# Attention layer of a graph and transformer kernel: the values are projected ahead of the queries and keys, and the first head's scores and shifts are made inside the stage of the queries and keys

## The chip, the cores and the metric

The kernel runs on one core of one Trainium2 chip. The metric is the device time of one execution in microseconds (us), lower is better. The core has an engine for matrix products (TensorE, PE in the rows; its loads of the stationary operand stand apart as PEld), one for vectors (VectorE, DVE), one for activations and copies (ScalarE, ACT), one for general work (GpSimd, POOL), and SyncE (SP), which issues the transfers between main memory (DRAM in the code) and the on-chip memory. Each engine runs its own list of instructions in order; they meet through semaphores, on which an instruction can wait.

## The reference, cut to what matters

The program is a relational graph convolution, a small expert layer, a graph attention network and last an attention layer with twelve heads over 1250 tokens. Only the last one is touched:

```
logits = x_flat @ W_gate.T + b_gate
...
qkv = qkv_base + sparse_out.reshape(b, s, 3 * d)
qkv = qkv.reshape(b, s, 3, H, head_dim).transpose(2, 0, 3, 1, 4)
q, k, v = (qkv[0], qkv[1], qkv[2])
attn = jax.nn.softmax(jnp.einsum('bhqd,bhkd->bhqk', q, k) * scale, axis=-1)
out = jnp.einsum('bhqk,bhkd->bhqd', attn, v)
out = out.transpose(0, 2, 1, 3).reshape(b, s, d)
return out @ W_proj.T + b_proj
```

Here d is 768, the heads are 64 wide, and x has 1250 rows, which the kernel treats as 10 tiles of 128 tokens (1280 with padding).

## The kernel before, in words

The program is a row of phases. A phase opens its own buffers and semaphores, runs one list of instructions on each engine, and ends with all engines meeting; nothing of the next phase starts before.

The attention layer's phases around the change are, in this order: the features are turned and split into two parts (`attn_f0`, `attn_f1`, a high and a low part of each number); `queries_keys_phase` (names begin with `qk_`); `project_phase` with the name `values`; `attention_phase` (names begin with `attn_`).

**Queries and keys.** There are 12 jobs `j` of 128 output columns each: in the kernel before, six for the queries, then six for the keys. A job's weights (128x896 numbers) are loaded by SP, ACT copies the high part `w_hi`, DVE makes the low part `w_lo` (L3025). A job has three chunks `c` of tokens, 512, 512 and 256 wide, so there are 36 chunks `i = 3j + c`. For each PE does 21 matmuls (L2996) into one of four PSUM banks `prod`; DVE adds the bias (L3043, `value`), ACT copies the high part `hi` (L3018), DVE makes the low part `lo` one chunk later (L3035). When a job's three chunks are done, SP stores `hi` and `lo` to the DRAM tensor `attn_qk` (L2979, L2980) and then loads the weights of the job three further on.

**Values.** Two jobs of 384 columns, with the tokens in rows: `attn_v`, and the largest magnitude of each row in `attn_v_most`.

**Attention.** For each head SP loads eight pieces of 64x1280 from `attn_qk` (L3126) into five buffers, of which there are three sets. A first pass makes scores: for a tile of 128 queries, six matmuls against all 1250 keys (L3164, L3166) into three PSUM banks, from which DVE takes each query's maximum (L3284). The ten maxima of a head become a shift, which PE turns (L3173), DVE copies and SP writes as two rows into `q_shift` (L3133). A second pass makes the scores with keys in rows and the shift included (`turn`, L3185 and L3186), ACT takes the exponential (L3253), and products with the values follow. The second pass of a head runs beside the first pass of the next one. Head 0 has no earlier head: at the phase's beginning its ten tiles of scores run alone, in two sets of three banks by turns (`score_banks`), and between their maxima DVE makes the low half of the values' split (L3275), whose high half ACT has made (L3236). After that PE scores three tiles of head 1 and reaches the first `turn`.

Of the kernel before, what the change touches and what calls it, by code (L numbers as in the profile page):

```python
# [12 lines left out]
P = 128  # L13
# [2931 lines left out]
def queries_keys_phase(nc, f_hi, f_lo, w_t, b_lora, b_qkv, qk_dram):  # L2945
# [3 lines left out]
    with Phase(nc, "qk") as ph:  # L2949
# [6 lines left out]
        prod = [ph.ps(f"prod{k}", [P, 512]) for k in range(4)]  # L2956
        bias_in, w_hi_s, w_lo_s, multiplied, value_s, hi_s, lo_s = (ph.sem(x) for x in (
            "bias_in", "w_hi_made", "w_lo_made", "multiplied", "value", "hi", "lo"))
        raw_in = [ph.sem(f"raw_in{k}") for k in range(2)]
        stored = [ph.sem(f"stored{k}") for k in range(2)]  # L2960
        with nc.Block() as block:
            @block.sync
            def _(sp):
                def load(j):
                    if j >= 2:
                        sp.wait_ge(w_lo_s, j - 1)
                    sp.dma_start(raw[:, j % 2, 0:KB, :], by_block(w_t, j * P, (j + 1) * P)).then_inc(raw_in[j % 2], 16)
                    sp.dma_start(raw[:, j % 2, KB, :], b_lora[:, j * P:(j + 1) * P]).then_inc(raw_in[j % 2], 16)
# [4 lines left out]
                for j in range(QB):  # L2973
                    if j + 2 < QB:
                        load(j + 2)

                    sp.wait_ge(lo_s, (j + 1) * NC)
                    rows = slice(j % KB * P, (j % KB + 1) * P)
                    sp.dma_start(qk_dram[j // KB * 2, rows, :], hi[:, j % 2, :].bitcast(F32)).then_inc(stored[j % 2], 16)  # L2979
                    sp.dma_start(qk_dram[j // KB * 2 + 1, rows, :], lo[:, j % 2, :].bitcast(F32))\  # L2980
                        .then_inc(stored[j % 2], 16)
                for k in range(2):
                    sp.wait_ge(stored[k], QB // 2 * 32)

            @block.tensor
            def _(pe):
                f, w = (f_hi, f_lo), (w_hi, w_lo)
                for j in range(QB):
                    pe.wait_ge(w_lo_s, j + 1)
                    for c, (t0, nt) in enumerate(CHUNKS):  # L2990
# [8 lines left out]
                        last.then_inc(multiplied, 1)  # L2999

            @block.scalar
            def _(act):
# [6 lines left out]
                for j in range(QB):  # L3009
                    for c, (t0, nt) in enumerate(CHUNKS):  # L3010
# [4 lines left out]
                        if c == 0 and j >= 2:  # L3015
# [3 lines left out]
                            .then_inc(hi_s, 1)  # L3019

            @block.vector
            def _(v):
                def weight(j):
                    v.wait_ge(w_hi_s, j + 1)
                    v.tensor_tensor(w_lo[j % 2][:, :, :], raw[:, j % 2, :, :], w_hi[j % 2][:, :, :].bitcast(F32),  # L3025
                                    ALU.subtract).then_inc(w_lo_s, 1)
                v.wait_ge(bias_in, 16)
# [9 lines left out]
                for j in range(QB):  # L3037
                    for c, (t0, nt) in enumerate(CHUNKS):
# [4 lines left out]
                        v.tensor_scalar(value[:, i % 2, 0:nt * P], prod[i % 4][:, 0:nt * P], bias[:, j:j + 1], None,  # L3043
# [3 lines left out]
                        if c == 1 and j + 1 < QB:  # L3047
                            weight(j + 1)
                second(QB * NC - 1)


def attention_phase(nc, qk_dram, v_rows, v_most, ident, out):

    with Phase(nc, "attn") as ph:
# [3 lines left out]
        KEYS_AT = [(0, 512), (512, 512), (1024, N - 1024)]  # L3058
        SETS, AHEAD, RING, LAG = 3, 10, 7, 4
        VW, LOW = 2 * HC + 2, HC + 2  # L3060
        WIDE = max(nt for _, nt in TURNS) * P
        SHIFT_TOP = 15 * 0.6931471805599453 * HC ** 0.5
        q_both = [ph.sb(f"q_both{k}", [P, NP], F32R) for k in range(SETS)]
        k_twice = [ph.sb(f"k_twice{k}", [P, NP], F32R) for k in range(SETS)]
        k_low = [ph.sb(f"k_low{k}", [P, NP], F32R) for k in range(SETS)]
        q_shift = [ph.sb(f"q_shift{k}", [P, NP], F32R) for k in range(SETS)]
        k_ones = [ph.sb(f"k_ones{k}", [P, NP], F32R) for k in range(SETS)]
        ones = ph.sb("ones", [1, P])
        values = ph.sb("values", [P, NT, HEADS, VW], F16)
        v_top, v_power = ph.sb("v_top", [P, 1]), ph.sb("v_power", [P, 1])  # L3070
        v_scale = ph.sb("v_scale", [P, 1])
        v_peak = ph.sb("v_peak", [1, 1])
# [11 lines left out]
        small, v_step, v_turned, v_hi_s, v_lo_s = (ph.sem(x) for x in (  # L3084
            "small", "v_step", "v_turned", "v_hi", "v_lo"))
# [22 lines left out]
        def score_banks(j):  # L3108


            return 3 * (j % 2) if j < NT else 0
# [359 lines left out]
```

## Time and profile before

| | us |
|---|---|
| median of 3 runs | 4598.72 |
| lowest and highest run | 4594.43, 4602.05 |
| profiled execution, its own time | 4604.09 |
| its span in the profile | 4602.5 |
| PE busy | 4120.5 (90%) |
| DVE busy | 2336.2 (51%) |
| ACT busy | 1140.7 (25%) |
| POOL busy | 180.8 (4%) |

The profiled execution is 5.4 us above the median of the runs; 1.6 us of its time lie outside the span. The shares are means over phases that differ a good deal: what a phase waits for is read from its own stretch of the trace. Times in rows are counted from the span's start.

### The profile page before, as it was taken

The numbers are of one execution on the slowest core, as the hardware profiler recorded it, in microseconds if no ns is written. First come the engines' busy times: TensorE is split into PE (matmuls) and PEld (weight loads), VectorE is DVE, ScalarE is ACT, GpSimd is POOL, SyncE is SP. The second block draws the span as 40 slices with busy tenths as digits, with TensorE's granted clock in tenths as the row PEclk, the third lists the DMA queues.
The fourth block names the chain that finished last, engine by engine and source line by source line (L and its number), as shares of the span: only waits on it lengthen the run. The fifth ranks groups of instructions, "written<-read, shape, count | busy, mean of one in ns | idle before, by whom it ended". The sixth has DMA issues, their size and how long they took to land. (4 is left out here: it accounts for less than half of the span.)

```text
span 4602.5 us, 70007 instructions
## 1 busy us (share of the span) xinstructions
PE 4120.5 (90%) x26991; PEld 2730.3 (59%) x26991; DVE 2336.2 (51%) x4570; ACT 1140.7 (25%) x2194; POOL 180.8 (4%) x223
## 2 busy tenths in 40 slices
PE   3995999999997899999999798799798859879997
PEld 2663555555555455555555588347544458757777
DVE  8985433333335433333333445668843833367774
ACT  5651111101101111111111221104411412047772
POOL 0000000000000000000000000000000000022220
PEclk9997999999998999999999899899999959989999
DMA  3771211121211111111111110422142114143322
GB/s 91 160 158 49 80 51 33 50 54 55 55 54 66 47 54 52 54 53 53 51 53 23 56 42 3 156 51 85 42 132 76 46 51 136 65 92 71 71 48 92
DMA packets 309786, 312.17 MB, mean 68 GB/s; under 512 B 174819, under 2 KB 265643, under 8 KB 309342
## 3 DMA queue, kind: packets, MB, share of 16 engines
q1 hardware_dynamic: 290286, 246.74, 20.0%
q0 software_dynamic: 10528, 52.71, 3.2%
q10 hardware_dynamic: 8656, 8.25, 0.5%
q8 instruction: 229, 3.75, 0.4%
q14 instruction: 87, 0.71, 0.1%
HBM read 239.31 MB, written 68.20 MB: 67 GB/s over the span
## 5 line engine op out<-in xcount | busy, mean ns | idle before, releaser
L1031 PE MATMUL rgcn_sums<-rgcn_counts,x_part 128*128 128x512 f16 (+1 forms) x5760 | 1022.5, 340 | 5.7 <-issue 5.3
L1031 PEld LDWEIGHTS rgcn_sums<-rgcn_counts,x_part 128*128 128x128 f16 x5760 | 560.7, 98 | 459.2 <-issue 7.6
L1003 PE MATMUL rgcn_prod<-w_hi,rgcn_m_hi 128*128 128x384 f16 x2160 | 707.0, 327 | 27.3 <-DVE rows L1117 27.3
L1003 PE MATMUL rgcn_prod<-w_lo,rgcn_m_hi 128*128 128x384 f16 x2160 | 707.1, 327 | 0.0
L1003 PE MATMUL rgcn_prod<-w_hi,rgcn_m_lo 128*128 128x384 f16 x2160 | 706.8, 327 | 0.0
L1065 ACT ACTIVATE rgcn_m_hi<-rgcn_mean 128x512 f16<-128x512 f32 (+1 forms) x324 | 173.0, 551 | 1503.8 <-DVE rgcn_mean L1106 1399.6
L1117 DVE SCALAR_TENSOR_TENSOR rows<-rgcn_prod,rgcn_unscale,rows 128x384 f32<-128x384 f32 x360 | 221.9, 617 | 561.5 <-PE rgcn_prod L1003 561.5
L1106 DVE TENSOR_TENSOR rgcn_mean<-rgcn_sums,rgcn_inv 128x512 f32<-128x512 f32 (+1 forms) x288 | 161.0, 587 | 643.0 <-PE rgcn_sums L1031 633.0
L1003 PEld LDWEIGHTS rgcn_prod<-w_hi,rgcn_m_hi 128*128 128x128 f16 x2160 | 211.8, 98 | 169.7 <-DVE rows L1117 28.9
L1003 PEld LDWEIGHTS rgcn_prod<-w_hi,rgcn_m_lo 128*128 128x128 f16 x2160 | 211.8, 98 | 140.7 <-issue 1.7
L1003 PEld LDWEIGHTS rgcn_prod<-w_lo,rgcn_m_hi 128*128 128x128 f16 x2160 | 211.8, 98 | 140.8 <-issue 1.4
L3253 ACT ACTIVATE attn_e<-attn_banks 128x384 f32<-128x384 f32 (+1 forms) x360 | 191.2, 531 | 134.1 <-PE attn_banks L3186 134.1
L3284 DVE TENSOR_REDUCE attn_least<-attn_banks 128x1 f32<-128x1250 f32 x120 | 175.0, 1459 | 81.0 <-PE attn_banks L3166 81.0
L2566 PE MATMUL agg_banks<-gat_xl,agg_weight 128*128 128x258 f32 x800 | 182.9, 387 | 30.0 <-DVE agg_weight L2496 30.0
L1092 DVE TENSOR_TENSOR rgcn_m_lo<-rgcn_mean,rgcn_m_hi 128x512 f16<-128x512 f32 (+1 forms) x324 | 191.1, 590 | 24.9 <-ACT rgcn_m_hi L1065 11.4
L3245 ACT ACTIVATE attn_p_hi<-attn_e 128x384 f16<-128x384 f32 (+1 forms) x360 | 203.3, 565 | 0.0
L2566 PEld LDWEIGHTS agg_banks<-gat_xl,agg_weight 128*128 128x128 f32 x800 | 150.4, 191 | 62.5 <-DVE agg_weight L2496 42.2
L411 DVE TENSOR_SCALAR adj_hot_key<-adj_ids,adj_own 128x640 f16<-128x640 f16 x480 | 183.0, 381 | 0.0
L3308 DVE TENSOR_TENSOR attn_p_lo<-attn_e,attn_p_hi 128x512 f16<-128x512 f32 (+2 forms) x240 | 142.3, 597 | 36.2 <-ACT attn_p_hi L3245 34.9
L3164 PE MATMUL attn_banks<-attn_k_twice,attn_q_both 128*128 128x512 f32 x360 | 141.1, 392 | 21.5 <-DMA attn_k_ones<-attn_qk 12.6
L1059 ACT ACTIVATE w_hi<-w_raw,rgcn_scale 128x4608 f16<-128x4608 f32 x18 | 74.5, 4136 | 331.9 <-DVE rgcn_unscale L1132 331.9
L491 PE MATMUL adj_acc<-adj_hot_key,adj_hot_source 128*128 128x320 f16 x480 | 138.1, 305 | 18.8 <-DVE adj_hot_key L411 17.0
(454 smaller groups left out, 6867.5 us busy)
## 6 DMA issues: line engine op xcount, KB each, us to landing
w_raw<-gnn_w POOLq DMA_DIRECT2D x18, 2304.0 KB, 9.3
rgcn_counts<-edge_counts SPq DMA_DIRECT2D x320, 128.0 KB, 2.1
edge_counts<-adj_stage SPq DMA_DIRECT2D x80, 320.0 KB, 3.2
proj_none<-no_edge SPq DMA_DIRECT2D x20, 640.0 KB, 4.1
experts_raw<-L_ffn_W SPq DMA_DIRECT2D x8, 1152.0 KB, 5.6
rgcn_counts<-edge_counts SPq DMA_DIRECT2D x160, 56.5 KB, 1.8
rgcn_inv<-inverse_degrees POOLq DMA_DIRECT2D x32, 256.0 KB, 8.7
attn_qk<-qk_hi SPq DMA_DIRECT2D x12, 640.0 KB, 3.0
```

The lines of the kernel that those rows point to most:

```text
L411: v.tensor_scalar(hot_key[:, n % HOT, :], ids[:, :], mine[:, 1:2], None, ALU.is_equal)\
L1003: last = pe.matmul(prod[h][:, 0:HD], a[k][:, f, at], b[w_k][:, f, half(h)], start=f == 0 and b is w_hi and a is m_hi, stop=f == KB - 1 and ...
L1031: last = pe.matmul(sums[f][:, 0:width(c)], part[:, s, f * P:(f + 1) * P], counts[:, s % CS, 0:width(c)], start=s == 0 and part is x_hi, st ...
L1065: act.activation(m_hi[k][:, f, 0:width(c)], mean[:, f % 2, 0:width(c)], ACT.Copy)\
L1092: v.tensor_tensor(m_lo[k][:, f, 0:width(c)], mean[:, f % 2, 0:width(c)], m_hi[k][:, f, 0:width(c)], ALU.subtract).then_inc(m_lo_made, 1)
L1106: last = v.tensor_tensor(mean[:, f % 2, 0:width(c)], sums[f][:, 0:width(c)], inv[:, inv_row, 0:width(c)], ALU.mult)
L1117: v.scalar_tensor_tensor(out=out[:, t, half(h)], in0=prod[h][:, 0:HD], scalar=unscale[w_k][:, 0:1], in1=out[:, t, half(h)], op0=ALU.mult, ...
L2566: last = pe.matmul(banks[:, bank(g, k), 0:c + 2], weight[:, n % RING, k * P:(k + 1) * P], xl[:, s, at_head(groups[g][1])], start=s == 0, s ...
L3245: act.activation(p_hi[n % RING][0:m, 0:nt * P], e[n % ERING][0:m, 0:nt * P], ACT.Copy).then_inc(hi_s, 1)
L3253: act.activation(e[n % ERING][0:m, 0:nt * P], turned[n % 3][0:m, 0:nt * P], ACT.Exp, scale=HC ** -0.5).then_inc(exp_s, 1)
L3284: v.tensor_reduce(least[:, h % 2, t:t + 1], banks[:, bank:bank + 3, :].rearrange("p b c -> p (b c)")[:, 0:N], AXX, ALU.max, negate=True).t ...
L3308: v.tensor_tensor(p_lo[n % RING][0:m, 0:nt * P], e[n % ERING][0:m, 0:nt * P], p_hi[n % RING][0:m, 0:nt * P], ALU.subtract).then_inc(lo_s, 1)
```

## The change

The values are projected first, then the queries and keys. The jobs of the queries and keys alternate (query, key, query, ...), so that head 0's rows are complete after two jobs. After the stores of job 2, SP issues the eight loads of head 0. Beside the chunks each engine gets extra work, by a function `beside(i)` that it calls at the end of its part of chunk `i`: PE one small matmul at chunk 2 in the place of two at the start of attention, the ten tiles of scores of head 0 at chunks 13 to 22, and the turning of the shift at chunk 24; ACT the high halves of the values at chunks 8 to 17; DVE the scale of the values at chunks 1 and 4, their low halves at chunks 9 to 18, the maxima at chunks 14 to 23, the shift at 23 and its copy at 25. The scores have one set of three PSUM banks there (`qk_banks`). `attention_phase` begins with the loads of heads 1 and 2 and head 1's scores.

```diff
+HEAD_SETS = ("q_both", "k_twice", "k_low", "q_shift", "k_ones")
+KEYS_AT = [(0, 512), (512, 512), (1024, N - 1024)]
+SHIFT_TOP = 15 * 0.6931471805599453 * HC ** 0.5
+VW, LOW = 2 * HC + 2, HC + 2
...
+def head_loads(tiles, qk_dram, h):
+
+    q_both, k_twice, k_low, q_shift, k_ones = tiles
+    rows = slice(h * HC, (h + 1) * HC)
+    return [(dest, qk_dram[plane_, rows, :]) for dest, plane_ in (
+        (q_both[0:HC], 0), (q_both[HC:P], 1), (k_twice[0:HC], 2), (k_twice[HC:P], 2), (k_low[0:HC], 3), (k_low[HC:P], 3),
+        (q_shift[0:HC], 0), (k_ones[0:HC], 3))]
...
-def queries_keys_phase(nc, f_hi, f_lo, w_t, b_lora, b_qkv, qk_dram):
+def queries_keys_phase(nc, f_hi, f_lo, w_t, b_lora, b_qkv, qk_dram, ident, v_rows, v_most, values, v_scale, head0):
...
+        banks = ph.ps("banks", [P, 3, 512])
+        turned = ph.ps("turned", [P, P])
...
+        SCORE0, V0 = 13, 8
...
+            return j % 2 * KB + j // 2
...
+                    if j == 2:
+                        sp.wait_ge(stored[0], 32)
+                        sp.wait_ge(stored[1], 32)
+                        sp.wait_ge(blank_s, 2)
+                        for dest, source in head_loads(head0, qk_dram, 0):
+                            sp.dma_start(dest.bitcast(F32), source).then_inc(head_in, 16)
...
+                def beside(i):
+
+                    t = i - SCORE0
+                    if i == 2:
+                        pe.wait_ge(v_spread, 1)
+                        pe.matmul(turned[:, :], spread[:, :], ident[:, :], start=True, stop=True).then_inc(v_turned, 1)
+                    if t == 0:
+                        pe.wait_ge(head_in, 8 * 16)
+                    if 0 <= t < NT:
+                        if t:
+                            pe.wait_ge(most_s, t)
+                        at = slice(t * P, (t + 1) * P)
+                        for c, (k0, wide) in enumerate(KEYS_AT):
+                            pe.matmul(banks[:, c, 0:wide], q_both[:, at], k_twice[:, k0:k0 + wide], start=True, stop=False)
+                            last = pe.matmul(banks[:, c, 0:wide], q_both[:, at], k_low[:, k0:k0 + wide], start=False, stop=True)
+                        last.then_inc(scored, 1)
+                    if t == NT + 1:
+                        pe.wait_ge(shift_s, 2)
+                        pe.transpose(turned[0:2 * NT, :], shift[:, :, :].rearrange("p k t -> p (k t)"), ident[:, :])\
+                            .then_inc(shift_turned, 1)
...
+                        beside(i)
...
+                        if V0 <= i < V0 + NT:
+                            act.wait_ge(v_s, 7)
+                            t = i - V0
+                            act.activation(values[:, t, :, 0:HC], v_rows[:, t, :].rearrange("p (h c) -> p h c", c=HC), ACT.Copy,
+                                           scale=v_scale[:, 0:1]).then_inc(v_hi_s, 1)
...
+                def beside(i):
+                    t = i - SCORE0 - 1
+                    if i == 1:
+                        v.tensor_reduce(v_top[:, :], v_most[:, :], AXX, ALU.max).then_inc(v_s, 1)
+                        v.wait_ge(v_s, 1)
+                        v.tensor_scalar(spread[:, :], ident[:, :], 0.0, v_top[:, 0:1], ALU.mult, ALU.add).then_inc(v_spread, 1)
+                    if i == 4:
+                        v.wait_ge(v_turned, 1)
+                        v.tensor_reduce(v_top[:, :], turned[:, :], AXX, ALU.max).then_inc(v_s, 1)
+                        v.wait_ge(v_s, 2)
+                        power_below(v, v_s, 2, v_top[:, :], v_power[:, :], v_scale[:, :])
+                        v.memset(values[:, :, :, HC:LOW], 1.0).then_inc(v_s, 1)
+                    if V0 < i <= V0 + NT:
+                        u = i - V0 - 1
+                        v.wait_ge(v_hi_s, u + 1)
+                        v.scalar_tensor_tensor(out=values[:, u, :, LOW:VW],
+                                               in0=v_rows[:, u, :].rearrange("p (h c) -> p h c", c=HC),
+                                               scalar=v_scale[:, 0:1], in1=values[:, u, :, 0:HC],
+                                               op0=ALU.mult, op1=ALU.subtract).then_inc(v_lo_s, 1)
+                    if 0 <= t < NT:
+                        v.wait_ge(scored, t + 1)
+                        v.tensor_reduce(least[:, t:t + 1], banks[:, :, :].rearrange("p b c -> p (b c)")[:, 0:N], AXX, ALU.max,
+                                        negate=True).then_inc(most_s, 1)
+                    if t == NT - 1:
+                        v.wait_ge(most_s, NT)
+                        v.tensor_scalar(shift[:, 0, :].bitcast(F32R), least[:, :], SHIFT_TOP, None, ALU.add).then_inc(shift_s, 1)
+                        v.wait_ge(shift_s, 1)
+                        v.scalar_tensor_tensor(out=shift[:, 1, :].bitcast(F32R), in0=least[:, :], scalar=SHIFT_TOP,
+                                               in1=shift[:, 0, :], op0=ALU.add, op1=ALU.subtract).then_inc(shift_s, 1)
+                    if t == NT + 1:
+                        v.wait_ge(shift_turned, 1)
+                        v.tensor_copy(shift_rows[:, :], turned[0:2 * NT, :]).then_inc(rows_s, 1)
...
+                        beside(i)
...
-        def score_banks(j):
...
-                for h in range(SETS):
+                    for dest, source in head_loads(sets[k], qk_dram, h):
+                        sp.dma_start(dest.bitcast(F32), source).then_inc(qk_in[k], 16)
+                for h in range(1, SETS):
                     load(h)
-                sp.wait_ge(ones_s, 2 * SETS)
+                sp.wait_ge(ones_s, 2 * (SETS - 1))
...
-                pe.wait_ge(ones_s, 2 * SETS)
-                for j in range(NT):
-                    scores(j, (0, 1, 2))
+                pe.wait_ge(ones_s, 2 * (SETS - 1))
...
-                act.wait_ge(v_step, 4)
-                for t in range(NT):
-                    act.activation(values[:, t, :, 0:HC], v_rows[:, t, :].rearrange("p (h c) -> p h c", c=HC), ACT.Copy,
-                                   scale=v_scale[:, 0:1]).then_inc(v_hi_s, 1)
...
-                for j in range(NT):
-                    largest(j)
-                    value_low(j)
...
-    queries_keys_phase(nc, f_hi, f_lo, w_qkv_t, b_lora, b_qkv, qk_dram)
...
+    head0 = [left_sb(f"attn_{x}0", [P, NP], F32R) for x in HEAD_SETS]
+    values = left_sb("attn_values", [P, NT, HEADS, VW], F16)
+    queries_keys_phase(nc, f_hi, f_lo, w_qkv_t, b_lora, b_qkv, qk_dram, ident, v_rows, v_most, values, v_scale, head0)
...
-    attention_phase(nc, qk_dram, v_rows, v_most, ident, attended)
+    attention_phase(nc, qk_dram, values, v_scale, head0, ident, attended)
```

What the diff doesn't say is where the extra work stands in each engine's list. In the stage of queries and keys, on DVE at chunks 13 and 14 of the kernel before (`qk_prod1` and `qk_prod2` are the banks of these chunks; the last two rows are chunk 15's: its value, and the low part of chunk 14, which is 256 wide):

```order
L3043 TENSOR_SCALAR qk_value<-qk_prod1,qk_bias 128x512
L3035 TENSOR_TENSOR qk_lo<-qk_value,qk_hi 128x512
L3025 TENSOR_TENSOR qk_w_lo1<-qk_raw,qk_w_hi1 128x896
L3043 TENSOR_SCALAR qk_value<-qk_prod2,qk_bias 128x256
L3035 TENSOR_TENSOR qk_lo<-qk_value,qk_hi 128x512
L3043 TENSOR_SCALAR qk_value<-qk_prod3,qk_bias 128x512
L3035 TENSOR_TENSOR qk_lo<-qk_value,qk_hi 128x256
```

and of the changed kernel:

```order
L3153 TENSOR_SCALAR qk_value<-qk_prod1,qk_bias 128x512
L3145 TENSOR_TENSOR qk_lo<-qk_value,qk_hi 128x512
L3103 TENSOR_TENSOR qk_w_lo1<-qk_raw,qk_w_hi1 128x896
L3120 SCALAR_TENSOR_TENSOR attn_values<-attn_v,attn_v_scale,attn_values 128x12x64
L3153 TENSOR_SCALAR qk_value<-qk_prod2,qk_bias 128x256
L3145 TENSOR_TENSOR qk_lo<-qk_value,qk_hi 128x512
L3120 SCALAR_TENSOR_TENSOR attn_values<-attn_v,attn_v_scale,attn_values 128x12x64
L3126 TENSOR_REDUCE qk_least<-qk_banks 128x1
L3153 TENSOR_SCALAR qk_value<-qk_prod3,qk_bias 128x512
L3145 TENSOR_TENSOR qk_lo<-qk_value,qk_hi 128x256
```

Each chunk has its low half of the values (L3120) and from chunk 14 on its maximum (L3126), both behind the chunk's own `qk_value` (L3153), low part (L3145) and, in a job's second chunk, weights (L3103).

On PE at the same place, the end of chunk 14 and the beginning of chunk 15, before:

```order
L2996 MATMUL qk_prod2<-attn_f0,qk_w_hi0 128x256
L2996 MATMUL qk_prod2<-attn_f1,qk_w_hi0 128x256
L2996 MATMUL qk_prod2<-attn_f0,qk_w_lo0 128x256
L2996 MATMUL qk_prod3<-attn_f0,qk_w_hi1 128x512
L2996 MATMUL qk_prod3<-attn_f1,qk_w_hi1 128x512
L2996 MATMUL qk_prod3<-attn_f0,qk_w_lo1 128x512
```

and of the changed kernel, with a tile of scores between them (its first matmul waits for DVE's maximum of the tile before, since both tiles use `qk_banks`):

```order
L3068 MATMUL qk_prod2<-attn_f0,qk_w_hi0 128x256
L3068 MATMUL qk_prod2<-attn_f1,qk_w_hi0 128x256
L3068 MATMUL qk_prod2<-attn_f0,qk_w_lo0 128x256
L3053 MATMUL qk_banks<-attn_k_twice0,attn_q_both0 128x512
L3054 MATMUL qk_banks<-attn_k_low0,attn_q_both0 128x512
L3053 MATMUL qk_banks<-attn_k_twice0,attn_q_both0 128x512
L3054 MATMUL qk_banks<-attn_k_low0,attn_q_both0 128x512
L3053 MATMUL qk_banks<-attn_k_twice0,attn_q_both0 128x226
L3054 MATMUL qk_banks<-attn_k_low0,attn_q_both0 128x226
L3068 MATMUL qk_prod3<-attn_f0,qk_w_hi1 128x512
L3068 MATMUL qk_prod3<-attn_f1,qk_w_hi1 128x512
```

The six matmuls of the tile now stand between two chunks, ten times in the stage.

On PE at the beginning of the attention phase, before (the first two rows find the values' scale, then come ten tiles of head 0, of which one is shown in part):

```order
L3212 MATMUL attn_banks<-ident,attn_v_top 1x128
L3214 MATMUL attn_banks<-attn_v_peak,attn_ones 128x1
L3164 MATMUL attn_banks<-attn_k_twice0,attn_q_both0 128x512
L3166 MATMUL attn_banks<-attn_k_low0,attn_q_both0 128x512
L3164 MATMUL attn_banks<-attn_k_twice0,attn_q_both0 128x512
L3166 MATMUL attn_banks<-attn_k_low0,attn_q_both0 128x512
```

and of the changed kernel (the first row is the last matmul of the queries and keys, and set 1 of the buffers is head 1's):

```order
L3068 MATMUL qk_prod3<-attn_f0,qk_w_lo1 128x256
L2991 UNCONDITIONAL_BRANCH
L3249 UNCONDITIONAL_BRANCH
L3260 MATMUL attn_banks<-attn_k_twice1,attn_q_both1 128x512
L3262 MATMUL attn_banks<-attn_k_low1,attn_q_both1 128x512
L3260 MATMUL attn_banks<-attn_k_twice1,attn_q_both1 128x512
```

The two small matmuls and the ten tiles of head 0 are gone from here, and head 1's scores come first.

## Rows read from the trace of the kernel before

**Rows 1.** Busy time by stretch: queries and keys, values, beginning of attention, rest.

```profile
core 0: us, PE busy (x) PEld busy (x) DVE busy (x) ACT busy (x) POOL busy (x), PEclk, DMA share, GB/s
3779.96:3945.33 165.37, 151.57 (x756) 126.36 (x756) 54.31 (x84) 30.41 (x48) 0.00 (x0) 0.96 0.40 129
3945.33:4034.87 89.54, 75.64 (x420) 75.32 (x420) 27.97 (x42) 4.89 (x2) 0.00 (x0) 0.92 0.11 36
4034.87:4087.00 52.13, 26.19 (x85) 19.82 (x86) 29.04 (x35) 8.37 (x11) 10.01 (x9) 0.67 0.69 151
4087.00:4506.00 419.00, 410.14 (x4964) 317.13 (x4963) 320.02 (x486) 324.71 (x720) 122.55 (x120) 1.00 0.26 58
```

**Rows 2.** Timeline at the beginning of attention, SP, then PE.

```profile
4034.87 1.17 SPq L3126 DMA_DIRECT2D attn_q_both<-attn_qk  x2
...
4049.36 0.77 PE L3164 MATMUL attn_banks<-attn_k_twice,attn_q_both 128*128 128x512 f32 x1 [12.64 <-DMA attn_k_ones<-attn_qk]
...
4051.61 0.66 PE L3164 MATMUL attn_banks<-attn_k_twice,attn_q_both 128*128 128x512 f32 x1
...
4053.36 0.50 PE L3164 MATMUL attn_banks<-attn_k_twice,attn_q_both 128*128 128x512 f32 x1
...
4054.49 0.28 PE L3166 MATMUL attn_banks<-attn_k_low,attn_q_both 128*128 128x226 f32 x1
4055.66 0.50 PE L3164 MATMUL attn_banks<-attn_k_twice,attn_q_both 128*128 128x512 f32 x1 [0.89 <-DVE attn_least L3284]
...
4075.55 0.80 PE L3164 MATMUL attn_banks<-attn_k_twice,attn_q_both 128*128 128x512 f32 x1 [0.73 <-DVE attn_shift_rows L3302]
```

**Rows 3.** Timeline in the same stretch, DVE: low half and maximum.

```profile
4053.22 1.01 DVE L3275 SCALAR_TENSOR_TENSOR attn_values<-attn_v,attn_v_scale,attn_values 128x768 f16<-128x768 f32 x1
4054.15 1.45 DVE L3284 TENSOR_REDUCE attn_least<-attn_banks 128x1 f32<-128x1250 f32 x1
```

**Rows 4.** Waits in queries and keys: us in total, times, longest.

```profile
DVE qk_value L3043 <- PE qk_prod L2996: 98.4, 25, 6.7
```

**Rows 5.** Timeline in queries and keys: PE, DVE.

```profile
3860.22 0.40 PE L2996 MATMUL qk_prod<-attn_f,qk_w_hi 128*128 128x256 f32 x2
...
3860.41 0.75 DVE L3043 TENSOR_SCALAR qk_value<-qk_prod,qk_bias 128x512 f32<-128x512 f32 x1 [3.81 <-PE qk_prod L2996]
...
3862.89 0.48 DVE L3043 TENSOR_SCALAR qk_value<-qk_prod,qk_bias 128x256 f32<-128x256 f32 x1
3863.29 0.68 DVE L3035 TENSOR_TENSOR qk_lo<-qk_value,qk_hi 128x512 fp32r<-128x512 f32 x1
...
3922.97 0.75 DVE L3043 TENSOR_SCALAR qk_value<-qk_prod,qk_bias 128x512 f32<-128x512 f32 x1 [3.82 <-PE qk_prod L2996]
3923.64 0.69 DVE L3035 TENSOR_TENSOR qk_lo<-qk_value,qk_hi 128x512 fp32r<-128x512 f32 x1
3924.23 1.09 DVE L3025 TENSOR_TENSOR qk_w_lo<-qk_raw,qk_w_hi 128x896 fp32r<-128x896 f32 x1
```

**Rows 6.** Timeline in queries and keys: SP.

```profile
3869.13 0.33 SPq L2979 DMA_DIRECT2D attn_qk<-qk_hi  x1
...
3869.98 0.92 SPq L2967 DMA_DIRECT2D qk_raw<-w_qkv_t  x1
```

**Rows 7.** Six us after idles of PE, nine such stretches; columns as in Rows 1.

```profile
400.04:406.04 6.00, 6.00 (x59) 5.35 (x60) 5.90 (x12) 0.60 (x1) 0.00 (x0) 0.72 0.70 293
...
2660.63:2666.63 6.00, 6.00 (x14) 4.70 (x15) 0.00 (x0) 0.00 (x0) 0.00 (x0) 0.51 0.59 197
2729.63:2735.63 6.00, 6.00 (x26) 4.85 (x27) 0.10 (x1) 1.32 (x2) 0.00 (x0) 1.00 0.63 197
...
4509.51:4515.51 6.00, 5.54 (x31) 4.86 (x32) 3.85 (x8) 3.78 (x9) 0.00 (x0) 0.72 0.84 277
```

**Rows 8.** Timeline, PE: the idles ahead of the second and third of these.

```profile
2660.63 0.80 PE L1290 MATMUL experts_hid<-f_part,experts_w_hi 128*128 128x512 f32 x1 [3.18 <-DVE experts_w_lo L1384]
...
2729.63 0.74 PE L1290 MATMUL experts_hid<-f_part,experts_w_hi 128*128 128x512 f32 x2 [3.18 <-DVE experts_w_lo L1384]
```

More of the change, by code:

```diff
@@ L2956, in queries_keys_phase @@
         prod = [ph.ps(f"prod{k}", [P, 512]) for k in range(4)]
+        banks = ph.ps("banks", [P, 3, 512])
+        turned = ph.ps("turned", [P, P])
+        v_top, v_power, spread = ph.sb("v_top", [P, 1]), ph.sb("v_power", [P, 1]), ph.sb("spread", [P, P])
+        least, shift = ph.sb("least", [P, NT]), ph.sb("shift", [P, 2, NT])
+        shift_rows = ph.sb("shift_rows", [2 * NT, P], F32R)
+        q_both, k_twice, k_low, q_shift, k_ones = head0
+        v_s, v_spread, v_turned, v_hi_s, v_lo_s, blank_s, ones_s, head_in, scored, most_s, shift_s, shift_turned, rows_s, shift_in = (
+            ph.sem(x) for x in ("v_small", "v_spread", "v_turned", "v_hi", "v_lo", "blank", "ones", "head_in", "scored",
+                                "most", "shift", "shift_turned", "shift_rows", "shift_in"))
+        SCORE0, V0 = 13, 8
         bias_in, w_hi_s, w_lo_s, multiplied, value_s, hi_s, lo_s = (ph.sem(x) for x in (
@@ L2960, in queries_keys_phase, with job @@
         stored = [ph.sem(f"stored{k}") for k in range(2)]
+        def job(j):
+            return j % 2 * KB + j // 2
         with nc.Block() as block:
@@ L3042, in _ @@
                             v.wait_ge(lo_s, i - 1)
-                        v.tensor_scalar(value[:, i % 2, 0:nt * P], prod[i % 4][:, 0:nt * P], bias[:, j:j + 1], None,
+                        v.tensor_scalar(value[:, i % 2, 0:nt * P], prod[i % 4][:, 0:nt * P], bias[:, job(j):job(j) + 1], None,
                                         ALU.add).then_inc(value_s, 1)
@@ L3048, in _, with attention_phase @@
                             weight(j + 1)
+                        beside(i)
                 second(QB * NC - 1)
-def attention_phase(nc, qk_dram, v_rows, v_most, ident, out):
+def attention_phase(nc, qk_dram, values, v_scale, head0, ident, out):
     with Phase(nc, "attn") as ph:
@@ L3057, in attention_phase @@
         NC, STEPS = len(TURNS), len(TURNS) * NT
-        KEYS_AT = [(0, 512), (512, 512), (1024, N - 1024)]
         SETS, AHEAD, RING, LAG = 3, 10, 7, 4
-        VW, LOW = 2 * HC + 2, HC + 2
         WIDE = max(nt for _, nt in TURNS) * P
[L3062 to L3072, printed above, removed]
+        sets = [head0, *([ph.sb(f"{x}{k}", [P, NP], F32R) for x in HEAD_SETS] for k in range(1, SETS))]
+        q_both, k_twice, k_low, q_shift, k_ones = zip(*sets)
         least = ph.sb("least", [P, 2, NT])
@@ L3156, in scores @@
                     h, t = divmod(j, NT)
-                    k, at, bank = h % SETS, slice(t * P, (t + 1) * P), score_banks(j)
+                    k, at, bank = h % SETS, slice(t * P, (t + 1) * P), 0
                     if t == 0:
-                        pe.wait_ge(qk_in[k], (h // SETS + 1) * LOADS * 16)
-                    if keys[0] == 0 and j >= (2 if j < NT else 1):
-                        pe.wait_ge(most_s, j - (j < NT))
+                        pe.wait_ge(qk_in[k], uses_of(h) * LOADS * 16)
+                    if keys[0] == 0 and j > NT:
+                        pe.wait_ge(most_s, j - NT)
                     for b in keys:
```

124 lines of the change are left out of this document (54 added, 70 removed).

## The prediction

> **What bounds the kernel now.** I read the busy times by stretch first. From the first load of the queries and keys to the first load of the values PE works 151.57 of 165.37 us, DVE 54.31 and ACT 30.41 [rows 1]: PE sets the pace there, and DVE waits for it 98.4 us [rows 4]. So anything added to PE's list in that stage, and anything PE has to wait for, lengthens it at full price, while work added to DVE or ACT is free only as long as PE doesn't wait for it. At the beginning of attention PE works only 26.19 of 52.13 us [rows 1]. The timeline shows why: the first load is issued at 4034.87, the first scores start at 4049.36, released by the last load of head 0, and head 1's first scores start at 4075.55 [rows 2]. So there are 14.49 us of loading and then 26.19 us (the same figure by chance) for head 0's ten tiles, in which DVE's low half and maximum alternate, 0.93 us from the start of the one to the next and 1.45 us for the maximum [rows 3]. The rest of attention has PE busy 410.14 of 419.00 us [rows 1] and isn't touched.
>
> **The gain.** Head 1's loads now come first in SP's list and head 1's scores first in PE's. They wait for eight loads of the same size, so the 14.49 us stay; the 26.19 us are gone, and nothing else stands between: **-26.2 us**. The values' scale lay under the loads before, so removing it there gives nothing. Ends: 24 to 28, should head 1's loads land somewhat later or earlier. The phases that change places keep their loads and their waits at either end; I take that at nothing, with 2 us either way, since the trace has each of these only in the old neighbourhood.
>
> **Score tiles on PE.** A tile at full clock runs from 4053.36 to the start of its last matmul at 4054.49, plus some 0.1 for that one: 1.23 us; at the low clock 4049.36 to 4051.61, 2.25 us [rows 2]. Nothing covers them in a stage that PE bounds. Ten at full clock: **+12.3**; all at the low clock 22.5, of which the difference is counted under the clock below.
>
> **The waits between tiles.** This is the main term. A tile may be scored only when DVE has taken the maximum of the tile before, since there is one set of banks. PE asks for that right behind chunk `i`; but DVE's list has this maximum behind its own work on chunk `i`, which begins only when PE has finished chunk `i`. So the maximum is never ready. At each of chunks 14 to 22 PE stands through DVE's whole part:
> - 0.19 us until DVE begins (PE could go on at 3860.22, DVE starts at 3860.41 [rows 5]);
> - the chunk's value and the low part of the chunk before: 0.40 + 0.59 us for a 256-wide chunk (3862.89 to 3863.29; 3923.64 to 3924.23), 0.67 + 0.59 for a job's second chunk (3922.97 to 3923.64) [rows 5]; a job's first chunk has a wide value and a 256-wide low part and is taken as 1.0 too;
> - in a job's second chunk the weights' low part, 1.09 us busy, 1.0 with the overlap that its neighbours show [rows 5];
> - up to chunk 18 a low half of the values, 0.93, then the maximum, 1.45 [rows 3];
> - 0.06 until PE starts (4055.60 to 4055.66 [rows 2, 3]).
>
> Chunks 14, 15, 17 and 18: 0.19 + 1.0 + 0.93 + 1.45 + 0.06 = 3.63 each, 14.5 together. Chunk 16, a second chunk: 4.9. Chunks 20 and 21, without a low half: 2.70, 5.4 together. Chunks 19 and 22, second ones without a low half: 3.96, 7.9 together. Sum **+32.7**. Behind the waiting matmul stand all of PE's further chunks, and behind those DVE's next values, so nothing is won back. Ends: 28 if DVE's pieces overlap more, 36 if a chunk's pieces wait for ACT as well.
>
> **The clock.** [...] The trace has nine idles of PE of 2.5 to 5.5 us that are followed by 6 us of nearly unbroken work (first, fourth, fifth and last of the nine in [rows 7]). In those 6 us the mean clock is 0.72, 0.51, 1.00, 0.72 in the rows shown: 6 us times what is missing to 1.00 is lost, 1.7, 2.9, 0 and 1.7 us; over all nine it is 16.7 us, 1.86 each. Two idles of the same 3.18 us stand for the spread, one costs 2.9, the other nothing [rows 7, 8]. The new waits are as long and come nine times: **+16.7**. Ends: nothing, and all low: the nine chunks behind the waits are three jobs of 151.57 / 12 = 12.6 us [rows 1], which would double (+37.9), and nine tiles at 2.25 for 1.23 (+9.2), 47 together. I take the mean, since eight of nine idles show the fall and all of the nine recover within the next stretch of work.
>
> [...]
>
> **The loads of head 0 inside the stage.** SP issues them behind job 2's stores, some 7 us after that job's matmuls end (DVE takes its last chunk at 3862.89, the store goes out at 3869.13 and the next issue at 3869.98 [rows 5, 6]). With 14.5 us for eight loads they land 21.6 us behind the job's end, up to 4 later if the stores are moved first. PE asks for them after one job and two wide chunks, 12.6 + 10.1 = 22.7 us. In SP's list the weights of job 5 stand behind the eight loads; they are 448 KiB to the loads' 2560, so 2.5 us more, and land at 24 to 28; after ACT's and DVE's halves (about 2 us) DVE is 0.4 to 4.5 us late for chunk 14. Together **+2**, ends 0 and 6.
>
> **Small pieces.** One small matmul at chunk 2 and the turning of the shift at chunk 24, each below the 0.77 of a wide one [rows 2]; at chunk 2 PE also waits for DVE's chain, 0.19 + 0.67 + 0.59 + 1.0 and two short ones, some 2.9 us against a chunk of 12.6 / 5 = 2.5. **+1.2**, ends 0 and 2.5. Taken at nothing: ACT's ten high halves (135 us of ACT are idle in the stage [rows 1]), the low halves at chunks 9 to 13, the last one excepted if the weights of job 5 are late, and the blanks on POOL, which has no work there [rows 1]. If their cover were gone they would cost what the waits above already hold for chunks 14 to 18, 0.93 each.
>
> **The sum:** -26.2 + 12.3 + 32.7 + 16.7 + 2 + 1.2 = +38.7 us. On the profiled execution's 4604.09 that is 4642.8; the median of the runs stands 5.4 below that execution, so I forecast 4637 us, 0.84% slower.
>
> **Rivals.**
> - *The clock holds at most waits.* The stage has 5 to 12 us of dense work between waits, and the idle before 2729.63 cost nothing [rows 7, 8]; against it, eight of nine did. With no fall the sum is +22.0, 4621 us; with half of the falls 4629. Chance 0.2. [...]
> - *The clock stays low through the waits.* In attention's first tiles it stays at 0.67 in the mean over 52 us [rows 1]; against it, the new stage has far longer work between idles. Then 47 for 16.7, +69, 4668 us. Chance 0.08.
> - *Faster: the maximum comes in time.* If DVE had the maximum of the tile before ready when PE asks (its list in another order than the rows show, or DVE's part shorter than a chunk with the request behind it), the waits and the clock's price go: -26.2 + 12.3 + 2 + 1.2 = -10.7, 4588 us. It decides where the nine waits with their clock cost 10.7 us in all, 1.2 each; DVE's value and maximum alone are 0.4 + 1.45 [rows 3, 5]. Chance 0.05.
> - *The gain is not there.* Head 1's loads could land later than head 0's did, or PE's first `turn` find another wait. Each us lost adds one; at 10 us the sum is 4647. Chance 0.07.
>
> **How the numbers follow.** The forecast has chance 0.6 with its own range 4626 to 4650. The range for 8 in 10 takes in most of the first rival and part of the last: 4614 to 4660. A change below 0.2% (9 us) can't be told from none in this kernel. Slower by more than that 0.89, within it 0.06 (the terms all at their small ends), faster 0.05.
>
> **What would show it.** In the profile after: nine waits of PE's `qk_banks` for DVE's `qk_least`, 2.5 to 5 us each, 31 to 33 us in sum (PE's idle in rows starts some 0.16 us late, as its modelled end lies behind the next possible start); granted clock in that stretch clearly below 1.00; the stage of queries and keys 60 to 70 us longer; the first exponential 26 us after attention's first load instead of 52. Wrong would be: waits under 1.5 us, a stage that grows by less than 30 us, or a beginning of attention that shrinks by much more than 26.

## The result and the profile after

The changed kernel takes **4638.11 us** in the median of 4 runs (4634.95 to 4639.29); the kernel before, run beside it, 4600.39 (4594.43 to 4602.33, 4 runs). The ratio is 1.0083, with a 95% interval of 1.0067 to 1.0099: slower by 31 to 46 us. The forecast was 4637 us.

The page of the changed kernel, its first part (busy time, share of the span, instructions):

```profile
span 4637.2 us, 70011 instructions
PE 4128.5 (89%) x26990; PEld 2736.0 (59%) x26990; DVE 2334.8 (50%) x4569; ACT 1139.9 (25%) x2194; POOL 181.0 (4%) x223
```

The busy times of the engines have hardly moved, PE's by 8 us, while the span has grown by 34.7. So over the whole program the added time is waiting, and by stretch one sees where. The same stretches as in [rows 1], PE's columns only; the values come first now, then queries and keys, the beginning of attention up to the first exponential, and the rest:

```profile
core 0: us, PE busy (x), PEclk, DMA share, GB/s
3776.19:3864.75 88.56, 74.52 (x420) 0.92 0.11 36
3864.75:4096.02 231.27, 183.22 (x819) 0.86 0.34 104
4096.02:4122.26 26.24, 8.31 (x21) 0.50 0.90 200
4122.26:4541.26 419.00, 409.03 (x4971) 1.00 0.26 59
```

Queries and keys took 165.37 us and take 231.27, 65.9 more: PE is busy 31.7 us longer there (ten tiles more, and matmuls at the low clock) and idle 34.2 longer. The granted clock in the stage fell from 0.96 to 0.86. The beginning of attention took 52.13 and takes 26.24, 25.9 less. The values are 1.0 shorter, the rest of attention is the same. 65.9 - 25.9 - 1.0 = +39.0 us; the phases ahead of the change were 3.8 us shorter in this execution than in the profiled one of before, and there the code is the same.

The waits in queries and keys of the changed kernel (us in total, times, longest):

```profile
PE qk_banks L3053 <- DVE qk_least L3126: 31.6, 9, 4.7
PE qk_banks L3053 <- DMA attn_k_ones<-attn_qk: 1.1, 1, 1.1
PE qk_turned L3045 <- DVE qk_spread L3110: 0.4, 1, 0.4
```

[Rows 4] showed DVE waiting for PE; here PE waits for DVE too, nine times, each time for the maximum of the tile before. The timeline of PE gives the first two tiles in part, and the first matmul of tiles 4 and 8 (idle before and its releaser in brackets):

```profile
3935.40 0.50 PE L3053 MATMUL qk_banks<-attn_k_twice,attn_q_both 128*128 128x512 f32 x1 [1.10 <-DMA attn_k_ones<-attn_qk]
3935.74 0.39 PE L3054 MATMUL qk_banks<-attn_k_low,attn_q_both 128*128 128x512 f32 x1
...
3936.53 0.28 PE L3054 MATMUL qk_banks<-attn_k_low,attn_q_both 128*128 128x226 f32 x1
...
3939.03 0.28 PE L3068 MATMUL qk_prod<-attn_f,qk_w_lo 128*128 128x256 f32 x1
3943.06 0.79 PE L3053 MATMUL qk_banks<-attn_k_twice,attn_q_both 128*128 128x512 f32 x1 [3.75 <-DVE qk_least L3126]
3943.65 0.63 PE L3054 MATMUL qk_banks<-attn_k_low,attn_q_both 128*128 128x512 f32 x1
...
3967.62 0.80 PE L3053 MATMUL qk_banks<-attn_k_twice,attn_q_both 128*128 128x512 f32 x1 [4.74 <-DVE qk_least L3126]
...
4009.60 0.80 PE L3053 MATMUL qk_banks<-attn_k_twice,attn_q_both 128*128 128x512 f32 x1 [2.55 <-DVE qk_least L3126]
```

And DVE in the idle ahead of 3943.06:

```profile
3937.69 1.09 DVE L3103 TENSOR_TENSOR qk_w_lo<-qk_raw,qk_w_hi 128x896 fp32r<-128x896 f32 x1 [2.00 <-ACT qk_w_hi L3080]
3938.70 1.01 DVE L3120 SCALAR_TENSOR_TENSOR attn_values<-attn_v,attn_v_scale,attn_values 128x768 f16<-128x768 f32 x1
3939.63 0.48 DVE L3153 TENSOR_SCALAR qk_value<-qk_prod,qk_bias 128x256 f32<-128x256 f32 x1
3940.02 0.68 DVE L3145 TENSOR_TENSOR qk_lo<-qk_value,qk_hi 128x512 fp32r<-128x512 f32 x1
3940.62 1.01 DVE L3120 SCALAR_TENSOR_TENSOR attn_values<-attn_v,attn_v_scale,attn_values 128x768 f16<-128x768 f32 x1
3941.55 1.45 DVE L3126 TENSOR_REDUCE qk_least<-qk_banks 128x1 f32<-128x1250 f32 x1
```

Read the two together: PE's last matmul of the chunk ends at 3939.31. DVE ends the low half of the chunk before and works without a gap through value, low part, low half and, last, the maximum, and only that lets PE go on. The banks that the maximum reads had been full since 3936.81. The first tile, ahead of the waits, runs at full clock (0.39 us for a matmul); all nine tiles behind a wait run at the low level (0.63).

The beginning of attention, PE's first scores and ACT's first exponential:

```profile
4110.85 0.76 PE L3260 MATMUL attn_banks<-attn_k_twice,attn_q_both 128*128 128x512 f32 x1 [23.19 <-DMA attn_k_ones<-attn_qk]
...
4122.26 1.08 ACT L3333 ACTIVATE attn_e<-attn_banks 128x512 f32<-128x512 f32 x2 [33.63 <-PE attn_banks L3282]
```

The first load is issued at 4096.02: 14.83 us of loading, where [rows 2] had 14.49, then head 1's scores at once.

### The profile page after: what moved, and what is told of

Same layout as the page of the kernel before. It is cut to its first block and busy times, and to the rows that moved or that the text cites. A ratio compares the mean times of both kernels' runs of the same rounds, so it can differ in the third digit from the quotient of the medians.

```text
span 4637.2 us, 70011 instructions
## 1 busy us (share of the span) xinstructions
PE 4128.5 (89%) x26990; PEld 2736.0 (59%) x26990; DVE 2334.8 (50%) x4569; ACT 1139.9 (25%) x2194; POOL 181.0 (4%) x223
## 3 DMA queue, kind: packets, MB, share of 16 engines
q8 instruction: 229, 3.75, 0.4%
## 5 line engine op out<-in xcount | busy, mean ns | idle before, releaser
L3344 DVE TENSOR_REDUCE attn_least<-attn_banks 128x1 f32<-128x1250 f32 x110 | 160.5, 1459 | 87.8 <-PE attn_banks L3262 87.8
L3068 PE MATMUL qk_prod<-attn_f,qk_w_hi 128*128 128x512 f32 (+1 forms) x504 | 145.9, 378 | 9.0 <-DVE qk_w_lo L3103 9.0
```

What stands on the lines that cost most here:

```text
L3068: last = pe.matmul(prod[i % 4][:, 0:nt * P], w[a][j % 2][:, kb, :], f[b][:, kb, t0 * P:(t0 + nt) * P], start=kb == 0 and (a, b) == (0, 0), ...
L3344: v.tensor_reduce(least[:, h % 2, t:t + 1], banks[:, 0:3, :].rearrange("p b c -> p (b c)")[:, 0:N], AXX, ALU.max, negate=True).then_inc(mo ...
```

## The experiments

The theory: DVE's place for the maximum, behind its own part of the chunk, makes nine waits, and these and the clock that they cost make the slowdown. Rivals: the tiles' own work on PE and the loads in the stage, or a clock that falls for another reason than the waits. The first four kernels shared 21 runs of the kernel before (4602.63 us), the next three 19 (4599.29), the last had 9 (4600.13). A ratio is against the runs of the kernel before that stood beside the run. "Stage" is the stretch from the first load of queries and keys (their bias) to the first load of attention, 165.37 us before; each kernel's stage is read from one profiled execution.

**The maximum first in DVE's part of a chunk.** In DVE's loop the maximum moves from the end of the part to ahead of its wait for the chunk:

```diff
+                        t = i - SCORE0 - 1
+                        if 0 <= t < NT:
+                            v.wait_ge(scored, t + 1)
+                            v.tensor_reduce(least[:, t:t + 1], ...).then_inc(most_s, 1)
                         v.wait_ge(multiplied, i + 1)
```

> DVE takes the maximum of a tile at the beginning of its part of the next chunk, ahead of that chunk's value, instead of at the end. Theory (the waits come from the place of the maximum in DVE's list, and the falls of the clock come from the waits): the nine waits of PE for qk_least, 31.6 us in the changed kernel's profile, are gone, the granted clock in the stage goes back to about 0.95, and the stage of queries and keys, 231.3 us in the changed kernel, takes 178 to 182. Time about 4590 us, 48 below the changed kernel's 4638 and 0.2% below the kernel before. Rival (a tile of scores between two chunks is what drops the clock, or DVE has no room for the maximum within a chunk): waits or low clock stay in part, 4605 us or more.

Measured: 4594.75 us, ratio 0.9986 (0.9977 to 0.9995); stage 185.89 instead of 231.27. The waits and a stretch of DVE:

```profile
PE qk_banks L3053 <- DVE qk_least L3149: 3.1, 3, 1.9
```

```profile
3939.40 1.46 DVE L3149 TENSOR_REDUCE qk_least<-qk_banks 128x1 f32<-128x1250 f32 x1
3945.40 0.75 DVE L3154 TENSOR_SCALAR qk_value<-qk_prod,qk_bias 128x512 f32<-128x512 f32 x1 [4.53 <-PE qk_prod L3068]
```

The same ten tiles with the same work on both engines, and 45.4 us of the stage are gone: they were the waits with the clock behind them. DVE is done with the maximum here and stands idle until PE has the next chunk. The stage was expected at 178 to 182 and the time at 4590, and both came out 4 to 5 us longer: three waits stay, 3.1 us in sum. The longest, 1.85 us, is at the second tile, where DVE is late with the weights of job 5 (it stands 1.99 us for them), and the tile behind it falls to the low level, 0.63 us for a matmul.

**The tile one chunk later.** PE asks for the maximum where it has long been taken:

```diff
-                    t = i - SCORE0
+                    t = i - SCORE0 - 1
```

> PE's tiles of scores stand one chunk later (chunks 14 to 23 instead of 13 to 22), DVE's list as in the changed kernel: the maximum that a tile waits for is now in DVE's part of the chunk before. Theory: as good as the maximum taken first, no waits of more than some tenths of a us, 4588 to 4591 us, and PE's wait of 1.1 us for the loads of head 0 is gone too. Rival (DVE's added work itself is too long for the chunks): waits of a us or more stay at the 256-wide chunks and the time is 4600 or more.

Measured: 4592.83 us, 0.998 (0.9971 to 0.9989); stage and waits (stage's row with the columns of [rows 1]):

```profile
3859.43:4041.76 182.33, 164.43 (x819) 137.36 (x819) 78.89 (x115) 38.69 (x58) 3.44 (x4) 0.96 0.43 132
```

```profile
PE qk_banks L3053 <- DVE qk_least L3126: 1.4, 3, 1.1
```

One number in PE's list takes away 48.9 us of the stage, with DVE's list untouched. The clock is back at 0.96. So, with the single set of banks kept, the order of the two lists decides whether PE stands. One wait of 1.1 us stays, against the expectation of some tenths, and the time is 1.8 above the expected range.

**The waits filled.** Fourteen matmuls whose result nothing reads, ahead of each of PE's nine waits; they add work only (the buffer `turned` is 512 wide for them):

```diff
                         if t:
+                            for _ in range(14):
+                                pe.matmul(turned[:, P:512], q_both[:, 0:P], k_low[:, 0:384], start=True, stop=True)
                             pe.wait_ge(most_s, t)
```

> Ahead of each of the nine waits PE does 14 more matmuls of 384 columns into an unused part of a bank (some 2.5 us at full clock), whose results nobody reads: PE waits as long as before, but is busy in most of it. Theory (the low clock is a price of PE standing idle in the waits, 16 to 18 us of the 65.9 by which the stage grew): the stage of queries and keys takes 213 to 216 us instead of 231.3, its clock is 0.94 or more, the time is 4619 to 4623. Rival (the clock falls for another reason, the change of operands or the short tiles): no change, 4636 to 4640; if the waits were no waits for DVE, the filling costs 9 times 2.5 us, 4660.

Measured: 4624.72 us, 1.0051 (1.0037 to 1.0065). The stage, and PE at the second tile:

```profile
3865.68:4081.35 215.67, 189.42 (x945) 160.05 (x945) 78.86 (x115) 38.69 (x58) 3.43 (x3) 0.95 0.36 111
```

```profile
3936.42 0.50 PE L3055 MATMUL qk_banks<-attn_k_twice,attn_q_both 128*128 128x512 f32 x1 [1.17 <-DMA attn_k_ones<-attn_qk]
...
3940.16 2.63 PE L3051 MATMUL qk_turned<-attn_k_low,attn_q_both 128*128 128x384 f32 x14
3944.11 0.50 PE L3055 MATMUL qk_banks<-attn_k_twice,attn_q_both 128*128 128x512 f32 x1 [1.33 <-DVE qk_least L3128]
3944.45 0.40 PE L3056 MATMUL qk_banks<-attn_k_low,attn_q_both 128*128 128x512 f32 x1
```

The second tile starts 7.69 us behind the first (7.66 in the changed kernel): DVE is as late as before. But the tile then runs at full clock, 0.40 us for a matmul instead of 0.63, and the stage is 15.6 us shorter with 126 matmuls more in it. That is what the clock cost, so far as the filling gives it back; the waits themselves stay. The stage lies in the expected range, the time 1.7 us above it. Against the tile one chunk later the stage is 215.67 - 182.33 = 33.3 us longer, at nearly the same clock: a second reading of what the waits alone cost.

**No tiles in the stage.** The ten tiles and their maxima are left out; head 0's queries and its shift are replaced by constants, so its result is another:

```diff
-                    if 0 <= t < NT:
-                        ...
-                        last.then_inc(scored, 1)
...
-                        v.tensor_reduce(least[:, t:t + 1], ...).then_inc(most_s, 1)
+                        v.memset(least[:, :], 0.0).then_inc(most_s, 1)
```

> The ten tiles of scores of head 0 and their maxima are left out: head 0's queries are set to zero by POOL after their load and its shift is a constant, so that only head 0's result differs. Everything else stays as in the changed kernel. This shows the gain by itself: theory 26 us less at the beginning of attention, 2 us for the small pieces in the stage, so about 4576 us. Rival (a part of the gain is not there, since head 1's loads or the new order of the phases cost something): 4582 or more. The difference to the kernel with the maximum first is the price of ten tiles at full clock, 12 to 14 us.

Measured: 4581.73 us, 0.9957 (0.9943 to 0.9971); stage 170.53, beginning of attention 25.72. So the gain stands, but the stage is 5.2 us longer than before without any tile in it, where 3.2 had been allowed for loads and small pieces, and the time is 5.7 above the 4576 expected, at the edge of the rival's range. The rival is right in that small terms cost more, but not at the beginning of attention. Against the maximum first the tiles cost 4594.75 - 4581.73 = 13.0 us, as expected. PE's waits there:

```profile
PE qk_prod L3065 <- DVE qk_w_lo L3100: 9.7, 2, 9.1
PE qk_prod L3065 <- DMA attn_k_ones<-attn_qk: 1.1, 1, 1.1
PE qk_turned L3050 <- DVE qk_spread L3107: 0.4, 1, 0.4
```

The kernel before had one wait of 8.1 us there, for its first weights. The second of the two waits for `qk_w_lo`, 0.7 us, is for the weights of job 5, which SP issues behind head 0's loads. So of the 5.2 us three new waits make 2.1 and the longer first wait 1.0; the rest has no price from the trace.

**Scores of head 0 in attention, all else as changed.** The stage keeps the loads of head 0 and the split of the values; the ten tiles, maxima and shift go back to attention's beginning, in two sets of banks by turns, behind head 0's loads of the stage and without the low halves between them:

```diff
+                sp.wait_ge(head_in, 8 * 16)
...
+                for j in range(NT):
+                    scores(j, (0, 1, 2))
...
+                for j in range(NT):
+                    largest(j)
```

> Only the values' scale and split and the loads of head 0 stay inside the stage of queries and keys; head 0's scores, maxima and shift are made at the beginning of attention again, in two sets of banks by turns, but there they need no load any more and have no low half of the values between the maxima, so they run while head 1's loads land. By the kernel before's rows a tile then takes DVE's 1.45 us and a little, ten some 17 us with the low clock at the start, the shift some 4 more, so head 1's scores begin about 21 us after attention's first load (40.7 before, 14.8 in the changed kernel), and the stage pays about 5 us for the small pieces and the loads. Theory (in the changed kernel PE is idle in the 14.8 us of loading, and tiles put there are free): about 4587 us, less than with the tiles in the stage. Rival (the low clock at the start of attention makes the tiles and the scores behind them as long as what they save): 4593 or more.

Measured: 4580.55 us, 0.9961 (0.9948 to 0.9975); stage 170.48, and 28.85 us from attention's first load to the first exponential. Attention's first load is issued at 4034.64; PE's first score tile, and head 1's first:

```profile
4034.69 0.76 PE L3226 MATMUL attn_banks<-attn_k_twice,attn_q_both 128*128 128x512 f32 x1 [8.39 <-PEq L74]
...
4053.09 0.50 PE L3226 MATMUL attn_banks<-attn_k_twice,attn_q_both 128*128 128x512 f32 x1 [0.37 <-DVE attn_shift_rows L3331]
```

The ten tiles begin with the loads, and head 1's scores begin 18.45 us after the first load, released by head 0's shift and no longer by the loads; in the changed kernel PE stood idle for the loads until 14.83. So the tiles cost 28.85 - 26.24 = 2.6 us there. The forecast, 21 us and a time of 4587, was too long by 2.5 and 6.5.

**The order of the phases alone.** The kernel before with the values ahead of queries and keys:

```diff
-    queries_keys_phase(nc, f_hi, f_lo, w_qkv_t, b_lora, b_qkv, qk_dram)
...
+    queries_keys_phase(nc, f_hi, f_lo, w_qkv_t, b_lora, b_qkv, qk_dram)
```

> The kernel before with the values projected ahead of the queries and keys and nothing else. Theory (the phases keep their loads, their waits at either end and their cold start in either order): no change, 4600 to 4604. Rival (the order itself gives or costs something, by the stores that the next phase waits for): 3 us or more to either side.

Measured: 4598.94 us, 0.9999 (0.999 to 1.0009). The swap costs and brings nothing that the times show, as the forecast assumed. Its trace settles two small things. The stage, which has no new work here, takes 166.38 us, 1.0 more than before, and PE waits 9.0 us for the stage's first weights (`qk_prod` for `qk_w_lo`), as in the changed kernel and for 8.1 in the kernel before. So that 0.9 belongs to the order of the phases and not to the moved work.

**The tile later, and head 0's loads behind the weights of job 5.**

```diff
-        SCORE0, V0 = 13, 8
+        SCORE0, V0 = 15, 8
...
-                    if j + 2 < QB:
+                    if j + 2 < QB and j != 3:
...
+                        load(5)
                         for dest, source in head_loads(head0, qk_dram, 0):
...
-                    t = i - SCORE0
+                    t = i - SCORE0 - 1
```

> As the kernel with PE's tiles one chunk later, but the weights of job 5 are issued ahead of the eight loads of head 0, and the tiles begin two chunks later (PE at chunks 16 to 25), so that nobody waits for these loads. Theory (the eight loads in front of job 5's weights cost 1 to 3 us in the stage): 1 to 3 us less than with the tiles one chunk later alone, about 4590. Rival (that wait is hidden, the rest of the stage's growth lies elsewhere): no difference.

Measured: 4587.01 us, 0.9974 (0.9964 to 0.9984); stage 180.07. The second wait for `qk_w_lo` is gone (10.1 us in two waits with the tile one chunk later, 8.9 in one here), and nobody waits for head 0's loads. By the times it can't be told from the tile one chunk later (0.998); the stage is 2.3 us shorter, as the theory had it, but two edits act at once here.

**Both: scores in attention, loads behind the weights.** The kernel with the scores in attention, with one more edit:

```diff
-                    if j + 2 < QB:
+                    if j + 2 < QB and j != 3:
...
+                        load(5)
                         for dest, source in head_loads(head0, qk_dram, 0):
```

> As e5_scores_in_attention, with the weights of job 5 issued ahead of the loads of head 0's first queries and keys. The stage of queries and keys of e5 took 170.48 us, 5.1 more than the 165.37 of before, and 0.7 to 1.0 of that stands at the weights of job 5, which come late there. In e2 and e7, where the same change of order of the loads is made, the ratio went from 0.9980 to 0.9974 and the stage from 182.3 to 180.1. If the loads in the stage are what the missing 5 us are, the stage comes to 167 to 169 and the ratio to 0.9950 to 0.9956 (about 2 us less than e5). Rival: the 5 us stand at the stage's start and at its end, where nothing of this edit acts; then the stage stays at 170 and the ratio at 0.996.

Measured: 4577.07 us (4575.34 to 4579.28), 0.9952 (0.9938 to 0.9965). By the times alone it can't be told from the kernel with the scores in attention; the traces differ. The stage and PE's wait for weights, first of that kernel:

```profile
3864.16:4034.64 170.48, 153.00 (x758) 127.89 (x758) 64.56 (x102) 38.69 (x58) 3.44 (x3) 0.96 0.46 141
```

```profile
PE qk_prod L3048 <- DVE qk_w_lo L3083: 11.2, 2, 9.1
```

and of this one:

```profile
3866.05:4032.98 166.93, 151.65 (x758) 126.57 (x758) 64.47 (x102) 38.67 (x58) 3.43 (x3) 0.97 0.47 144
```

```profile
PE qk_prod L3049 <- DVE qk_w_lo L3084: 9.0, 1, 9.0
```

A wait of 11.2 - 9.1 = 2.1 us for the late weights is gone, and the stage is 3.6 us shorter; the rest, 1.4, is PE's shorter busy time with the same 758 matmuls. Behind the stall in the kernel with the scores in attention, PE's matmuls go to the low level and come back:

```profile
3937.32 0.72 PE L3048 MATMUL qk_prod<-attn_f,qk_w_hi 128*128 128x512 f32 x2 [2.06 <-DVE qk_w_lo L3083]
...
3939.79 0.63 PE L3048 MATMUL qk_prod<-attn_f,qk_w_lo 128*128 128x512 f32 x1
...
3942.22 0.39 PE L3048 MATMUL qk_prod<-attn_f,qk_w_lo 128*128 128x512 f32 x1
```

The stage is now 1.6 us longer than before, and 0.6 longer than with the order of the phases alone (166.38): by these two executions that is all that the loads and the split cost in it. The ratio lies in the expected range and the stage just below its own. By the stage the rival does not hold, save for the 0.9 at the first weights. This kernel has the lowest median of the study.

## Why the prediction was right

| term | forecast, us | measured, us | from |
|---|---|---|---|
| beginning of attention | -26.2 | -25.9 | 26.24 for 52.13 |
| ten score tiles | +12.3 | +11.6 | stage of the tile later, loads behind weights (180.07, 1.5 of it waits) against that of both (166.93) |
| nine waits | +32.7 | +33.0 | the idles' 31.6 and 0.16 for each |
| clock | +16.7 | +15.6 to 18.9 | the filled waits; what is left of the stage's 65.9 |
| loads of head 0 | +2 | +1.1 | PE's wait for them |
| small pieces | +1.2 | +0.4 | PE's wait for `qk_spread` |
| first weights of the stage | 0 | +0.9 | 9.0 for 8.1, the same with the order alone |
| values | 0 | -1.0 | 88.56 for 89.54 |
| sum | +38.7 | +39.0 | 65.9 - 25.9 - 1.0 |

The upper end of the clock's row is 65.9 - 11.6 - 33.0 - 1.1 - 0.4 - 0.9. It is a remainder and holds whatever has no price of its own, as the last 2 us of the stage without tiles; with it the rows add up to 39.0, with the lower end to 35.7. The medians differ by 37.7.

- **The waits** came one by one as counted from the order of DVE's list: 3.75, 3.47, 4.74, 3.47, 3.47, 3.81, 2.55, 2.55, 3.82 of idle for 3.63, 3.63, 4.9, 3.63, 3.63, 3.96, 2.70, 2.70, 3.96. Eight are some 0.16 short, as forecast; the first is 0.12 long, since DVE is late there from the weights of job 5. The filled waits against the tile one chunk later give 33.3 us for the nine. That DVE's list is the cause is shown from both sides: its maximum earlier, or PE's request later, and all but 3.1 or 1.4 us of them is gone.
- **The clock.** Eight of nine idles had shown a fall in the kernel before, here nine of nine did. The mean of 1.86 us each was right: 1.7 by the filled waits, at most 2.1 by the remainder. That a mean over nine other idles, in other phases and with costs from 0 to 2.9, came so close is in part luck. The rival of a clock that holds is refuted, and so is the one of a clock that stays low, which would have cost 47 (an estimate, counted at half the speed; the lowest mean in the rows is the 0.51 of [rows 7]).
- **The faster rival** was refuted for the change as it is, but its price was right to a few us: with the waits gone the kernel takes 7.9 to 12.3 us less than the kernel before beside it, where 10.7 was worked out.
- **The small terms** came out small, 2.4 us with the first weights for 3.2 forecast, but not one by one. The loads and the late weights, allowed 2, came to 1.1 here because the wait for the loads and PE's first wait for the maximum cover nearly all of the late weights: DVE stood 2.0 us for them ahead of 3937.69, while PE had work. With the scores in attention nothing covers them, and the late weights cost 3.6. The 0.9 at the stage's first weights was not foreseen; it comes with the order of the phases, which the forecast took at nothing within 2 us, and why stays open. The 1.0 of the values is no effect of the change: with this order they took 88.56 to 90.76 us in the nine executions profiled, 89.54 before.

## What to carry to other kernels

Where two engines hand a buffer back and forth in written lists, look at what stands ahead of the releasing instruction on its engine: a request placed right behind a chunk, for a result that the other engine makes behind the same chunk, is late by that engine's whole part, however idle the engine is on average (here nine waits of 2.55 to 4.74 us, with DVE busy 34% of the stage). Work that is moved out of a stretch where it was exposed has to go where the receiving engine idles: ten tiles cost 11.6 us in the stage that PE bounds and 2.6 under head 1's loads. And price a stall of the matrix engine with the clock behind it, here about half as much again as the stalls themselves (15.6 to 18.9 us on 33.0).

## What the runs showed of the hardware

- In the changed kernel each of the nine idles of PE of 2.55 to 4.74 us in otherwise dense work was followed by a lower granted clock: all nine tiles behind them ran at 0.63 us for a matmul of 0.39. Matmuls that nobody reads, in the idle, kept the clock up in the stage (0.95 for 0.86) and were worth 15.6 us.
- A stall of 2.1 us that PE had for late weights made a stage 3.6 us longer, of which 1.4 is slower matmuls (0.63 us for 0.39).
- With the maximum first, an idle of 1.85 us was followed by the low level too (0.63 us for the tile's fourth matmul, 0.39 for its second), while two of 1.07 and 1.11 us were not (0.39 to 0.40 through the tile). No run changes the length of an idle and nothing else.
- The same code ahead of the stage ended at 3859.43 to 3866.05 us in the executions with the new order, so differences of the stage are taken from its own stretch, and a difference of 6 us between two single spans says nothing of the stage.
